# A macaron layer with a Mamba block: the end of each mamba stage interleaved with the next feed-forward tiles

### What does this kernel compute?

```python
def _layernorm(x, axis=-1, eps=1e-05): ...
def _L0_attn_ref(hidden_states, W_in, conv_w, conv_b, Wx, dt_ln_w, b_ln_w, c_ln_w, Wdt, dt_bias, A, D_param, W_out):
    proj = hidden_states @ W_in.T
    u, gate = jnp.split(proj, 2, axis=-1)
    x = jnp.transpose(u, (0, 2, 1))
    x = jax.lax.conv_general_dilated(x, conv_w[:, None, :], window_strides=(1,), padding=[(K - 1, 0)], ...)
    u = jax.nn.silu(jnp.transpose(x, (0, 2, 1)) + conv_b)
    dt, Bm, Cm = jnp.split(u @ Wx.T, [R, R + N], axis=-1)
    dt, Bm, Cm = _rmsnorm(dt, dt_ln_w), _rmsnorm(Bm, b_ln_w), _rmsnorm(Cm, c_ln_w)
    delta = jax.nn.softplus(dt @ Wdt.T + dt_bias)
    def step(state, xs):
        d_t, B_t, C_t, u_t = xs
        dA = jnp.exp(d_t[..., None] * A)
        state = dA * state + (d_t * u_t)[..., None] * B_t[:, None, :]
        return (state, jnp.einsum('bdn,bn->bd', state, C_t))
    init, xs = ...
    _, ys = jax.lax.scan(step, init, xs)
    y = jnp.swapaxes(ys, 0, 1) + u * D_param
    return (y * jax.nn.silu(gate)) @ W_out.T
def _L0_ffn_ref(x, gate_q, gate_s, up_q, up_s, down_q, down_s):
    Wg, Wu, Wd = dequant(gate_q, gate_s), dequant(up_q, up_s), dequant(down_q, down_s)
    h = jax.nn.silu(jnp.einsum('bsh,ih->bsi', x, Wg)) * jnp.einsum('bsh,ih->bsi', x, Wu)
    return jnp.einsum('bsi,hi->bsh', h, Wd)
x = x + 0.5 * _L0_ffn_ref(_layernorm(x, axis=-1), ...)
x = x + _L0_attn_ref(_layernorm(x, axis=-1), ...)
x = x + 0.5 * _L0_ffn_ref(_layernorm(x, axis=-1), ...)
```

### Which lines change?

`deltas` splits the eight delta products in two halves of four, and TensorE runs them behind the first and the second gate/up tile of the feed-forward; all eight now go to halves of the `acc` tiles, none to `gu`. ScalarE's share (`finish_mamba`: the copy of the transposed matrix, the softplus) moves behind the first tile's tanh. VectorE makes the low half of the transposed input (`x_low`) ahead of the normalisation of dt, B and C. VectorE's part counter goes in single scans (`DUO` is 5 parts instead of 3), and the two VectorE steps of a feed-forward tile and of a gate tile now follow each other directly; ScalarE's exponentials are dealt per s. The norm of `("m", 2)` is made inside `("g", 0)`. `PLAN` gives the duos to other places: m stages of chunks 1, 2, 3 go from 12, 12, 4 to 9, 9, 11, each g stage from 6 to 7, `(1, 1)`, `(1, 3)` and `(2, 2)` lose one, two and one.

```diff
--- before.py
+++ after.py
@@ -56,11 +56,12 @@
 PER_PASS = 2 * TURNS
 PER_CHUNK = PASSES * PER_PASS
 DUOS = NC * PER_CHUNK
+DUO = 2 * QN + 1
 
 
 STAGES = [(1, 0), ("m", 0), (1, 1), ("m", 1), (1, 2), ("g", 0), ("m", 2), (2, 0), ("g", 1), (1, 3), ("m", 3), (2, 1), ("g", 2), (2, 2), ("g", 3), (2, 3)]
 
-NEXT = {("m", 0): (1, 1), ("m", 1): (1, 2), (1, 2): ("g", 0), ("m", 2): (2, 0), (2, 0): ("g", 1), ("g", 1): (1, 3), ("m", 3): (2, 1), (2, 1): ("g", 2), (2, 2): ("g", 3)}
+NEXT = {("m", 0): (1, 1), ("m", 1): (1, 2), (1, 2): ("g", 0), ("g", 0): ("m", 2), ("m", 2): (2, 0), (2, 0): ("g", 1), ("g", 1): (1, 3), ("m", 3): (2, 1), (2, 1): ("g", 2), (2, 2): ("g", 3)}
 PREPARED = list(NEXT.values())
 EARLY = [n for n in PREPARED if n[0] == "g"]
 
@@ -69,18 +70,18 @@
 
 
 PLAN = {
-    (1, 1): (0, [0, 1, 1, 1, 1, 1, 1, 1, 1, 1, 1, 1, 1, 1]),
-    ("m", 1): (1, [2, 1, 1, 1, 1, 1, 1, 1], [1, 1]),
-    (1, 2): (1, [1, 1, 1, 1, 1, 1, 1, 1, 1, 1, 1, 1, 0, 0]),
-    ("g", 0): (1, [0, 1, 1, 1, 1, 1, 0, 0]),
-    ("m", 2): (1, [2, 1, 1, 1, 1, 1, 1, 1], [1, 1]),
-    (2, 0): (1, [1, 1, 1, 1, 1, 1, 1, 1, 1, 1, 1, 1, 1, 0]),
-    ("g", 1): (1, [0, 1, 1, 1, 1, 1, 0, 0]),
-    (1, 3): (2, [1, 1, 1, 1, 1, 1, 1, 1, 1, 1, 1, 1, 1, 1]),
-    ("m", 3): (1, [1, 0, 1, 0, 1, 0, 0, 0], [0, 0]),
+    (1, 1): (0, [0, 1, 1, 1, 1, 1, 1, 1, 1, 1, 1, 1, 0, 1]),
+    ("m", 1): (1, [1, 1, 1, 1, 1, 1, 0, 0], [1, 1]),
+    (1, 2): (0, [0, 1, 1, 1, 1, 1, 1, 1, 1, 1, 1, 1, 1, 1]),
+    ("g", 0): (1, [0, 1, 1, 1, 1, 1, 0, 1]),
+    ("m", 2): (1, [1, 1, 1, 1, 1, 1, 0, 0], [1, 1]),
+    (2, 0): (0, [0, 2, 1, 1, 1, 1, 1, 1, 1, 1, 1, 1, 1, 1]),
+    ("g", 1): (1, [0, 1, 1, 1, 1, 1, 0, 1]),
+    (1, 3): (1, [1, 1, 1, 1, 1, 1, 1, 1, 1, 1, 1, 1, 0, 1]),
+    ("m", 3): (1, [2, 2, 1, 1, 1, 1, 0, 0], [1, 1]),
     (2, 1): (0, [0, 1, 1, 1, 1, 1, 1, 1, 1, 1, 1, 1, 1, 1]),
-    ("g", 2): (1, [0, 1, 1, 1, 1, 1, 0, 0]),
-    (2, 2): (1, [1, 1, 1, 1, 1, 1, 1, 1, 1, 1, 1, 1, 0, 0]),
+    ("g", 2): (1, [0, 1, 1, 1, 1, 1, 0, 1]),
+    (2, 2): (1, [1, 1, 1, 1, 1, 1, 1, 1, 1, 1, 0, 0, 0, 1]),
 }
 for stage in STAGES:
     PLAN.setdefault(stage, (0, [0] * (IT if stage[0] in (1, 2) else DT)) + (([0, 0],) if stage[0] == "m" else ()))
...
 NORM_AT = DT - 3
 OPENS = {stage: "head" if STARTS[stage] == PER_CHUNK * c else "tiles" for stage, c in TAIL.items()}
 for stage in STAGES:
@@ -97,7 +100,7 @@
         assert STARTS[stage] >= PER_CHUNK * (stage[1] + 1)
     if OPENS.get(stage) == "tiles":
         assert STARTS[stage] + PLAN[stage][0] + sum(PLAN[stage][1][:TURNS]) <= PER_CHUNK * TAIL[stage]
-    if OPENS.get(stage) == "head":
+    if stage in TAIL:
         assert PLAN[stage][0] == 0 and PLAN[stage][1][0] == 0
 
 
@@ -242,7 +245,7 @@
         st = ctx.enter_context(nc.psum_tensor("st", [P, 2, QN, T], F32))
         tp = [g[:, :, :].rearrange("p a t -> p (a t)") for g in gu]
         wi = [[a[:, 0:T], a[:, T:2 * T]] for a in acc]
-        dt_p = [wi[1]] + [[g[:, 0, :], g[:, 1, :]] for g in gu] + [wi[0]]
+        dt_p = [wi[1], wi[0]] * 2
 
 
         x_in_s = [sem(f"x_loaded{c}") for c in range(NC)]
@@ -471,7 +474,8 @@
 
             def mamba(c, nxt):
                 before, tiles, behind = PLAN["m", c]
-                norm_rstd(("m", c))
+                if ("m", c) not in PREPARED:
+                    norm_rstd(("m", c))
                 duos(before)
                 for j in range(DT):
                     duos(tiles[j])
@@ -545,26 +549,27 @@
                                       bc_dram[c, w * N + p * 2 * QN:w * N + (p + 1) * 2 * QN, :].partition_broadcast(P)).then_inc(bc_s[m % 2], 16)
                     loaded[0] = m = m + 1
 
-            def decay():
+            def decay(s):
 
                 d = decayed[0]
                 c, p, jj, h = place(d)
-                if p == 0 and h == 0:
+                if s == 0 and p == 0 and h == 0:
                     act.wait_ge(mx_s, DT * c + 2 * jj + 2)
-                for s in range(2):
-                    if d:
-                        act.wait_ge(scan_s, 2 * d + s - 1)
-                    for i in range(QN):
-                        ins = nc.scalar.activation(dA[s][:, i, :], delta2[:, c % 2, 2 * jj + s, :], ACT.Exp,
-                                                   scale=a_sb[:, p, 2 * jj + s, QN * h + i:QN * h + i + 1])
-                    ins.then_inc(dA_s, 1)
-                decayed[0] += 1
-                load_bc()
+                if d:
+                    act.wait_ge(scan_s, 2 * d + s - 1)
+                for i in range(QN):
+                    ins = nc.scalar.activation(dA[s][:, i, :], delta2[:, c % 2, 2 * jj + s, :], ACT.Exp,
+                                               scale=a_sb[:, p, 2 * jj + s, QN * h + i:QN * h + i + 1])
+                ins.then_inc(dA_s, 1)
+                if s:
+                    decayed[0] += 1
+                    load_bc()
 
             def duos(n):
 
                 for _ in range(n):
-                    decay()
+                    decay(0)
+                    decay(1)
 
             def gate_up_high(i, n, b):
                 for s, w in enumerate((wg, wu)):
@@ -601,8 +606,12 @@
                     nc.scalar.activation(tbuf[:, s, :], gu[s][:, 0, :], ACT.Tanh, scale=0.5 / (SX * SW)).then_inc(t_s, 1)
 
                 def half(n):
-                    duos(min(tiles[n], 1))
+
+                    if tiles[n]:
+                        decay(0)
                     tanh(n // 2, n % 2)
+                    if tiles[n]:
+                        decay(1)
                     duos(max(tiles[n] - 1, 0))
 
                 if f == 0:
@@ -626,13 +635,16 @@
                 duos(before)
                 for n in range(IT):
                     half(n)
+                    if n == 0 and (layer, c) in TAIL:
+                        finish_mamba(TAIL[layer, c])
                     if n == TURNS and nxt:
                         normed(nxt)
 
             def mamba(c, nxt):
                 before, tiles, behind = PLAN["m", c]
                 duos(min(before, 1))
-                normed(("m", c))
+                if ("m", c) not in PREPARED:
+                    normed(("m", c))
                 duos(max(before - 1, 0))
                 transposed(("m", c))
                 act.wait_ge(hz_s, c // PER_BATCH + 1)
@@ -669,20 +681,25 @@
                     if c >= 2:
                         act.wait_ge(used_s, base("g", c - 2) + 2 * DT)
                     for j in range(DT + 1):
+                        if j < DT and tiles[j]:
+                            decay(0)
                         if j < DT:
                             conv_in(j)
-                            duos(tiles[j])
+                        if j < DT and tiles[j]:
+                            decay(1)
                         if j == NORM_AT + 2:
                             normed(nxt)
                         if j:
                             conv_out(j - 1)
+                        if j < DT and tiles[j]:
+                            duos(tiles[j] - 1)
                         if j >= 3:
                             y_init(j - 3)
                     act.wait_ge(wx_s, c + 1)
                     nc.scalar.activation(ssq.rearrange("p a e -> p (a e)"), acc[1][:, 0:TT * SSM], ACT.Square).then_inc(sq_s, 1)
+                    duos(behind[0])
                     for j in (DT - 2, DT - 1):
                         y_init(j)
-                    duos(behind[0])
                 else:
                     def conv_in(jj):
 
@@ -713,22 +730,26 @@
                             conv_tanh(jj - 1)
                         tap_0(jj)
                     conv_tanh(TURNS - 1)
+                    normed(nxt)
                     act.wait_ge(wx_s, c + 1)
                     for tt in range(TT):
                         nc.scalar.activation(ssq[:, tt, :], tp[tt][:, 0:SSM], ACT.Square).then_inc(sq_s, 1)
                         nc.scalar.activation(ssm[:, tt, :], tp[tt][:, 0:SSM], ACT.Copy).then_inc(ssm_s, 1)
                     for j in range(DT // 2):
                         y_init(j)
-                    normed(nxt)
+                transposed(nxt)
+                if not by_pe(c):
                     for j in range(DT // 2, DT):
                         y_init(j)
-                transposed(nxt)
+                duos(behind[1])
+
+            def finish_mamba(c):
+
                 act.wait_ge(sT_s, c + 1)
                 if c:
                     act.wait_ge(bcst_s, 16 * c)
                     act.wait_ge(wdt_s, DT * c)
                 nc.scalar.activation(ssmT[:], acc[0][0:SSM, 0:T], ACT.Copy).then_inc(ssmT_s, 1)
-                duos(behind[1])
                 for j in range(DT):
                     act.wait_ge(wdt_s, DT * c + j // 2 * 2 + 2)
                     nc.scalar.activation(delta2[:, c % 2, j, :], dt_p[j // 2][j % 2], ACT.Softplus, bias=dtb_sb[:, j:j + 1]).then_inc(mx_s, 1)
@@ -794,12 +815,12 @@
 
                 return (c + 1) % PER_BATCH != 0
 
-            def scan(d, s):
+            def scan(d, s, i):
 
```

(90 more changed lines are left out.)

### What does the profiler show before the change?

How to read it: one execution, slowest core, us unless ns; L and a number is a source line. 1 busy time by engine, 2 the same in 40 slices (tenths; PEclk the granted TensorE clock), 3 DMA queues, 4 the chain that set the end, 5 groups by cost and what they waited for, 6 DMA issues and landing times. The chain is left out here.

```text
span 1012.7 us, 12711 instructions
## 1 busy us (share of the span) xinstructions
PE 834.4 (82%) x4296; PEld 579.1 (57%) x4296; DVE 705.4 (70%) x1298; ACT 417.7 (41%) x1010; POOL 674.7 (67%) x450
## 2 busy tenths in 40 slices
PE   3897799858389986856997879959899787999798
PEld 2665676537356653654655546638666545666565
DVE  5872648859678886776987879954399878972212
ACT  5421654437454342656443344426554424431100
POOL 3210049979979986796999959974399986970000
PEclk9998779959669998986999889969799897999899
DMA  9984220105110033421012411004111250004000
GB/s 311 330 268 172 81 85 1 43 18 159 33 42 31 12 114 94 128 80 44 1 43 73 129 48 42 1 14 143 54 42 42 62 167 1 1 1 146 1 1 21
DMA packets 45377, 78.02 MB, mean 77 GB/s; under 512 B 4448, under 2 KB 19040, under 8 KB 45312
## 3 DMA queue, kind: packets, MB, share of 16 engines
q1 hardware_dynamic: 40704, 60.43, 19.2%
q10 hardware_dynamic: 4608, 16.78, 4.9%
HBM read 72.87 MB, written 4.33 MB: 76 GB/s over the span
## 5 line engine op out<-in xcount | busy, mean ns | idle before, releaser
L401 POOL TENSOR_TENSOR scanbuf<-u,scanbuf 128x1024 f32<-128x1024 f32 x128 | 301.5, 2356 | 75.2 <-DVE st L813 57.7
L558 ACT ACTIVATE dA<-delta,a_sb 128x256 f32<-128x256 f32 x512 | 221.3, 468 | 227.0 <-DVE st L813 226.8
L1099 PE MATMUL acc<-wd,hT_f 128*128 128x512 f32 x448 | 221.6, 621 | 28.4 <-DVE hT_f L900 28.0
L813 DVE TENSOR_TENSOR_SCAN st<-dA,carry,scanbuf 128x256 f32<-128x256 f32 x256 | 176.6, 741 | 28.0 <-ACT dA L558 14.8
L1085 PE MATMUL gu<-xT_f,wg 128*128 128x256 f16 x1344 | 177.1, 285 | 21.8 <-DVE xT_f L790 8.1
L813 DVE TENSOR_TENSOR_SCAN st<-dA,scanbuf 128x256 f32<-128x256 f32 x256 | 160.7, 680 | 49.1 <-ACT dA L558 30.2
L1085 PEld LDWEIGHTS gu<-xT_f,wg 128*128 128x128 f16 x1344 | 136.1, 102 | 97.0 <-issue 69.7
L1085 PE MATMUL gu<-xT_f,wu 128*128 128x256 f16 x1344 | 171.5, 279 | 0.0
L419 POOL TENSOR_TENSOR y<-y,scanbuf 128x512 f32<-128x512 f32 x128 | 162.4, 1269 | 10.9
L412 POOL TENSOR_TENSOR scanbuf<-scanbuf 128x512 f32<-128x512 f32 x128 | 162.3, 1268 | 11.1 <-DVE scanbuf L825 11.1
L825 DVE TENSOR_TENSOR scanbuf<-st,scanbuf 128x1024 f32<-128x1024 f32 x128 | 155.4, 1214 | 1.4
(11 more groups left out here) (87 smaller groups left out, 666.0 us busy)
## 6 DMA issues: line engine op xcount, KB each, us to landing
stream<-in_wstream SPq DMA_DIRECT2D x96, 256.0 KB, 2.7
scanbuf<-bc_scratch ACTq DMA_DIRECT2D x32, 512.0 KB, 4.5
stream<-diag_scratch SPq DMA_DIRECT2D x24, 256.0 KB, 2.6
scanbuf<-in_gate_q SPq DMA_DIRECT2D x6, 512.0 KB, 5.6
scanbuf<-in_gate_s SPq DMA_DIRECT2D x6, 512.0 KB, 6.7
scanbuf<-in_up_q SPq DMA_DIRECT2D x6, 512.0 KB, 7.3
scanbuf<-in_up_s SPq DMA_DIRECT2D x6, 512.0 KB, 8.3
y<-in_down_q SPq DMA_DIRECT2D x12, 256.0 KB, 4.5
```

The source lines that it names most:

```text
L401: nc.gpsimd.tensor_tensor(wbuf[:, 2 * h:2 * h + 2, :, :], u2[:, c % 2, 2 * jj:2 * jj + 2, :].unsqueeze(2).to_broadcast([P, 2, QN, T]), bcr ...
L558: ins = nc.scalar.activation(dA[s][:, i, :], delta2[:, c % 2, 2 * jj + s, :], ACT.Exp, scale=a_sb[:, p, 2 * jj + s, QN * h + i:QN * h + i ...
L813: ins = nc.vector.tensor_tensor_scan(st[:, s, i, :], dA[s][:, i, :], wbuf[:, 2 * h + s, i, :], init, ALU.mult, ALU.add)
L1099: ins = nc.tensor.matmul(acc[tt][:, :], hT[:, s, tt * P:(tt + 1) * P], tile(wd, it * 2 + s), start=starts, stop=ends)
```

### How fast was the old version?

| | |
|---|---|
| median of 3 runs | 1017.48 us (1014.26 to 1018.43) |
| profiled execution, its own time | 1014.49 us |
| its span | 1012.7 us |
| TensorE busy (PE) | 834.4 us, 82% |
| VectorE busy (DVE) | 705.4 us, 70% |
| GpSimd busy (POOL) | 674.7 us, 67% |
| ScalarE busy (ACT) | 417.7 us, 41% |
| mean granted TensorE clock | 0.901 |

### Did it help?

New time over old: 0.9944, so faster.

The changed kernel takes 1011.08 us (median of 12 runs, 1006.77 to 1014.88), the kernel before 1016.77 us beside it: ratio 0.9944, 95% interval 0.9929 to 0.9959. That is 5.7 us faster, a third of the 16.5 us forecast. The span of its profiled execution is 1010.4 us.

The account below looks back on a forecast made before the run. The prediction took TensorE to set the pace around the change while mostly waiting for VectorE. Its terms, -2.5, -14, -5 and +5 us, summed to -16.5 us: 1001 us, range 987 to 1014, faster at 0.80.

Parts of the forecast that it names:

- the interleaving: At the ends of the m stages: filling TensorE's waits saves 4 us in chunks 1 and 2, 3 in 0 and 3: -14 us.
- the dealing: In feed-forward halves: VectorE's two steps back to back, without a scan between, lengthen TensorE's waits for hT: +5 us.
- The plan: In m stages, at 2.5 us a duo: 7.5 us less in chunks 1 and 2 each, 12.5 more in 3: net -2.5.
- The norm made early: At chunk 2's m stage: the early norm takes away 5.22 us of TensorE idle ahead of its transposes: -5 us.

### Why was the prediction right in sign and wrong in size?

The kernel became 5.7 us faster, where 16.5 us were forecast. **The main cause: the interleaving of each m stage's end with the next feed-forward, the largest term of the forecast at -14 us, cost time.** With all four ends put back in the old order, and the rest of the change kept, the ratio to the kernel before was 0.9887 (0.9862 to 0.9912) instead of 0.9944 (0.9929 to 0.9959): the interleaving costs 5.8 us by the ratios, 7.5 us by the medians (1003.6 and 1011.08 us). The gain that was measured comes from the other three parts. That the forecast had the right sign is in part luck: its term for the dealing (the new order of VectorE's steps and scans) was wrong the other way, a cost of 5 us that turned out to be a gain of 5.1. Differences below are those of the ratios, times 1016.77 us, where nothing else is said.

Step by step:

- *The plan: three duos fewer ahead of the ends of chunks 1 and 2 at 2.5 us each, five more in chunk 3, net -2.5 us.* The directions were right. The m stages, from their transposes to the next stage's, became 8.6 and 9.4 us shorter (53.7 to 45.1, 53.7 to 44.3) and 15.7 us longer (38.3 to 54.0): net -2.3 us within them. With the old numbers of duos in the new code the kernel took 1015.03 us, ratio 1.0001 (0.9984 to 1.0019): the plan is worth 5.8 us, 4.0 by the medians. So some 2 to 3 us of it seem to lie outside those stretches, in the stages for which the sum had no term; where they lie was not traced.

- *The interleaving: 4 us less in chunks 1 and 2, 3 us less in chunks 0 and 3.* **This step failed.** The waits named in it did disappear: the 5.37 us ahead of chunk 1's small transposes became none, and the first down product came 19.4 instead of 26.9 us behind the last projection. The step priced the wait that was filled and not the chain that was pushed back. To put a gate/up tile ahead of the delta products makes the transposed dt, B and C later: in chunk 0 the matrix was copied at 133.16 us, with the old ends at 128.54. The second half of the softplus then waits 4.61 us for products behind the second tile, and ScalarE issues the loads of B and C behind that softplus, at 141.93 instead of 136.19 us. GpSimd's first product of the scan, which needs B, came at 148.70 us; with the old ends at 142.69. VectorE's first scan waited for it, and the second tile's two steps stood behind that scan in VectorE's order although their tanh was done at 146.21 us: they began at 151.68, and TensorE waited 3.66 us at the second down product, where it waited for nothing with the old ends. In chunk 2 a wait of 3.40 us at the first down product became one of 3.75 at the third; only in chunk 1 did the wait go and none come in its place. From the last projection to the sixth down product the interleaving gained 1.6 us in chunk 1 and lost 5.8, 1.1 and 2.1 us in chunks 0, 2 and 3.

- The late loads are what the loss hangs on, as moving one call shows: with the loads of B and C issued after four softplus instead of eight, TensorE's order unchanged, the kernel took 1001.27 us, ratio 0.9848 (0.9804 to 0.9892), 9.8 us less than the change. The second down product of chunk 0 waited for nothing, and the time came mainly out of the two feed-forward stages in which a chunk's scans begin at once: 92.6 to 86.2 us behind chunk 0, 83.5 to 80.4 us behind chunk 3. GpSimd's first product of the scan came 18.7 us behind the end of chunk 0's last projection instead of 25.0, both at a granted TensorE clock of 0.68 over the 19.3 us behind that projection. With the old ends it was 19.2 us at a clock of 0.59. So a low clock of TensorE in that stretch does not explain the loss. It may have a share in the 25.0 us: with the plan, the dealing or the norm put back, which leaves this end as it is, the product came after 22.3 to 23.0 us, at 0.77.

- Not all of those 9.8 us are a repair. With the old ends and the early loads together the kernel took 999.07 us, ratio 0.9843, against 0.9887 for the old ends alone: some 4.5 us of it seem to be had in either order, though the intervals (0.9796 to 0.9889 and 0.9862 to 0.9912) overlap. GpSimd's first product then came 15.7 us behind chunk 0's last projection, 3.5 us sooner than with the old ends alone. With the loads early the interleaved and the old ends agree (0.9848 and 0.9843). So of the 14 us nothing that these runs can show is left even then. The interleaved end still starts GpSimd later (18.7 us against 15.7 in chunk 0); that this just cancels what TensorE saves is a reading, not shown by a run of its own.

- In chunk 2, where scans of the chunk before are still under way, the changed kernel has 10.9 us on ScalarE from the copy of the transposed matrix to the next exponential (443.92 to 454.81). VectorE sits idle 8.56 us before its next scan, GpSimd 8.78 us before its next product of the scan; with the old ends the longest idle times there are 7.33 and 6.34 us.

- In chunk 0 a VectorE step that was ready at 146.21 us began at 151.68, behind a scan that the program puts ahead of it. The Trainium skill says on the page "TensorE: Matmul & The Clock Gate" (section "Architectural detail: the array is 16× 32×32, not 1× 128×128") that the queues of ScalarE and VectorE are strict first-in, first-out; the trace agrees.

- ScalarE changes its tables to softplus and back at each end, with 1.28 us for each load. The Trainium skill, "ScalarE: Activation LUTs" (section "What ACT_TABLE_LOAD costs"), gives about 1283 ns for a load; the trace agrees. Two of them stand in the 10.9 us of chunk 2, 2.6 us together.

- *The norm made early: -5 us.* Right: with the norm put back alone the kernel took 1014.99 us, ratio 0.9988 (0.9971 to 1.0004), 4.5 us more than the change. It pays although the gate stage it moved into grew, its products from 36.2 to 40.7 us, with VectorE waiting up to 3.2 us there for exponentials behind the norm.

- *VectorE's two steps back to back: +5 us.* Wrong in sign. With two scans put between them again, and ScalarE's exponentials no longer split around the tanh, the kernel took 1015.54 us, ratio 0.9994 (0.9975 to 1.0013), 5.1 us more; which of the two edits counts was not tried apart. The step took TensorE's 28.0 us of waits for hT, the finished half of a tile that the down product needs, as a sign that this order would make them worse. They are 21.8 us after the change and 24.0 with the old dealing alone put back, so the dealing made them slightly shorter, and the rest of the drop from 28.0 is not its doing. A half of the first feed-forward under scans went from 4.89 to 4.77 us. Where the rest of the 5.1 us lies is open.

The four parts, each undone alone, are worth -5.8 us (plan), +5.8 (interleaving), -4.5 (norm) and -5.1 (dealing). They sum to -9.6 us and not to -5.7. The intervals of the five ratios allow a gap of that size by chance, and parts undone one by one need not add up; it was not traced further.

### What carries over to other kernels?

Before work is put into a wait, follow what the waited-for result starts. Here the 5.37 us wait of TensorE was worth less than the early start of the next chunk's scans, whose loads are issued by the engine that was held up. Price an interleaving by when the *last* consumer of the delayed chain begins, here GpSimd's first product of the scan, and not by the wait that closes. And look at what a busy engine has in its order ahead of a call that could go: the call to issue the loads of B and C, moved up by four instructions, took 9.8 us off, where the whole change had brought 5.7.

### What did the runs show of the hardware?

VectorE's busy time is no measure of a better order: it rose from 705.4 to 720.7 us with the change, and with the old dealing alone put back it is 702.3 us, in a kernel 5.1 us slower. GpSimd, not TensorE's list of waits, shows how tightly the duos are packed: in stage (1, 1) its three instructions of a duo follow each other without an idle gap, 4.9 us a duo, before the change (173.98 to 178.86 us) and after it (181.63 to 186.52 us), while TensorE's half takes 4.9 us before and 4.77 us after. How late a chain starts may hang on the granted clock of the engine it waits for: with the same interleaved end of chunk 0, GpSimd's first product of the scan came 25.0 us behind the last projection where TensorE was granted 0.68 of its clock, and 22.3 to 23.0 us in three executions where it was granted 0.77.
